# Graph layers and LSTM on one core: the second weight product of the graph layers as one plain float32 product

## The chip, the cores and the metric

The kernel runs on 1 core of a Trainium2 chip. The metric is the device time of one execution in microseconds (us); less is better. Engines are named as in the profile: PE is TensorE (PEld its weight loads), ACT ScalarE, DVE VectorE, POOL GpSimd, SP SyncE. A time in the text without a unit is a place in the span, in us from its start.

## The reference

The inputs are x (32 graphs, 256 nodes, 128 features), an adjacency matrix adj (256 x 256) and weights; everything is float32. The reference has two blocks, each behind a LayerNorm and with a residual. Cut to what matters:

```python
h = jnp.maximum(_layernorm(x, axis=-1), 0.0)
x = x + _L0_gnn_ref(h, adj, ...)          # aggregation, W1, batch norm, relu, W2, batch norm
h = jnp.maximum(_layernorm(x, axis=-1), 0.0)
x = x + _L1_gnn_ref(h, adj, ...)

# _L1_gnn_ref: two graph layers, then LSTMs
h = jax.nn.relu(jnp.einsum('ts,bsh->bth', adj, x @ Wg0 + bg0))
h = jax.nn.relu(jnp.einsum('ts,bsh->bth', adj, h @ Wg1 + bg1))
for p in range(1, MAX_SKIP + 1):          # MAX_SKIP = 4
    nw = Tv // p
    wins = h[:, :nw * p, :].reshape(Bv * nw, p, Hd)
    last = _lstm_last(Wih[p - 1], Whh[p - 1], bih[p - 1], bhh[p - 1], wins)
    idx = jnp.arange(nw) * p + (p - 1)
    h = h.at[:, idx, :].set(last.reshape(Bv, nw, Hd))
```

The change is in the product `h @ Wg1` of the second of these two graph layers.

## The kernel before

**Two ways to multiply.** The kernel has a split product and a plain one. In the split one each operand is held as a head (the value rounded to the chip's rounded float32 type, `F32R`) and a tail (the value less the head), and three matmuls are added up in PSUM: head x head, head x tail, tail x head (the helper `three`, L474 to L476). Each tail costs a pass: ScalarE writes the head out of PSUM, VectorE reads PSUM again and subtracts the head. The plain one is a single matmul on `F32` tiles; it stands in the early aggregations (L498), the early products (L510) and the second product of the first block (L608, L621).

**Stages.** 0 to about 65 us: aggregation and first product of the first block. To about 100: its second product. To 206: the graph layers, this change's place. From 206 to the end at 464: the LSTM steps, and the rows written out.

**The graph layers.** The 32 graphs are 4 chunks i of 8 graphs; a chunk has two halves k of 4 graphs, 1024 columns in two PSUM banks (c = 0, 1). For each half:

1. rows: GpSimd computes the LayerNorm from statistics by VectorE (`next_stats`), ScalarE writes the head s_hi (L861), VectorE the tail s_lo (L1192);
2. `aggregate_rows`: 24 matmuls of 256 columns with adj into banks 2k, 2k+1;
3. ScalarE and VectorE take the aggregate out (`aggregated_head`, `aggregated_tail`), ScalarE seeds banks 4+2k, 5+2k with the bias (`seed_1`), and `first_weights` adds the product with Wg0, 6 matmuls of 512 columns. Its relu is r;
4. r leaves PSUM: `first_weights_head` on ScalarE (r_hi, L1053), `first_weights_tail` on VectorE (r_lo, L1438). Then `seed_2` writes the second bias into the same banks;
5. `second_weights` on TensorE (L692 to L694): for each of 8 blocks of 128 columns the block of r is the stationary operand and Wg1, 128 columns, the moving one. It is a split product: 24 matmuls, 4 blocks to a bank;
6. ScalarE and VectorE take the result out as s_hi and s_lo (L1077, L1447), and `second_aggregate` multiplies with adj once more (24 matmuls of 256 columns); h_hi and h_lo (L1082, L1453) go to the LSTM.

Between them stand the transposes of the residual rows (`rows_ahead`, L631, 8 transposes), which VectorE adds to x_row (`add_rows`, L1393). Only behind that can `next_stats` take the next statistics.

**What sets the order.** It is written out by hand, one program for each engine; engines meet at semaphores, and each engine works strictly in its program's order. Chunk 0 is interleaved with the end of the first block; chunks 1 to 3 go by `graph_layers`: TensorE runs first_weights of both halves, then both second_weights back to back, then both second_aggregates. Waits that matter here: `second_weights` waits for r_tail, bank by bank, and for x1_ready (the bank's rows added); `seed_2` waits for r_tail; `second_aggregate` waits for seeded_2 and, every two graphs, for u_tail (step 6); the ScalarE head of the next rows (`next_rows`) waits for h_ps, the end of the second_aggregate that reads the same half of s_hi. `add_rows` and the tails share VectorE in the order of `graph_layers` there.

Of the kernel before, what the change touches and what calls it, by code (L numbers as in the profile page):

```python
# [13 lines left out]
F32 = mybir.dt.float32  # L14
F32R = mybir.dt.float32r
ALU = mybir.AluOpType
# [7 lines left out]
def gnn_lstm_kernel(nc, x, adj, W1, b1, g1, be1, W2, b2, g2, be2,  # L24
# [23 lines left out]
    with ctx:  # L48
# [9 lines left out]
        def at(name, shape, dt, offset):  # L58
            return nc.alloc_sbuf_tensor_at(name, shape, dt, offset=base + offset)
# [35 lines left out]

        s_hi = at("s_hi", [P, 2, GC], F32R, AT_S)
        s_lo = at("s_lo", [P, 2, GC], F32R, AT_S + 8 * KIB)
        r_hi = at("r_hi", [P, 2, GC], F32R, AT_R)
        r_lo = at("r_lo", [P, 2, GC], F32R, AT_R + 8 * KIB)
        gate = at("gate", [P, SLOTS, GATES, BANK], F32, AT_Y)  # L100

        st1 = at("st1", [P, HH, 2 * NG, 6], F32, AT_R + 15 * KIB)
# [14 lines left out]
        def sb(name, shape, dt=F32):  # L117
            t = at(name, shape, dt, small["at"])
            small["at"] += -(-row_bytes(shape) // 32) * 32
            return t  # L120
# [2 lines left out]
        ident_r = sb("ident_r", [P, P], F32R)  # L123
        adj_hi = sb("adj_hi", [P, TT, N], F32R)
        adj_lo = sb("adj_lo", [P, TT, N], F32R)
        wg_hi = sb("wg_hi", [P, 2, P], F32R)
        wg_lo = sb("wg_lo", [P, 2, P], F32R)
        bias_rows = sb("bias_rows", [P, 2, N])
        vec = sb("vec", [P, ROWS])
        lbias = sb("lbias", [P, SKIP * GATES])  # L130
# [20 lines left out]
        def sem(name):  # L151
            return ctx.enter_context(nc.semaphore(name))
# [35 lines left out]
        y_ready, y_ps, x1_ready = sem("y_ready"), sem("y_ps"), sem("x1_ready")  # L188
        n_ready, n_head, n_tail = sem("n_ready"), sem("n_head"), sem("n_tail")
        agg2_ps, agg2_head, agg2_tail = (sem(n) for n in ("agg2_ps", "agg2_head", "agg2_tail"))  # L190
        r_ps, r_head, r_tail = sem("r_ps"), sem("r_head"), sem("r_tail")
        u_ps, u_head, u_tail = sem("u_ps"), sem("u_head"), sem("u_tail")
        h_ps, h_head, h_tail = sem("h_ps"), sem("h_head"), sem("h_tail")
        gates_ps = sem("gates_ps")
# [276 lines left out]
        def _(pe):  # L471
# [201 lines left out]
            def first_weights(i, k):  # L673

                pe.wait_ge(seeded_1, 2 * i + k + 1)
                for c in range(2):
                    pe.wait_ge(agg2_tail, 2 * (2 * i + k) + c + 1)
                    dst = ps[:, 4 + 2 * k + c, :]
                    cols = slice(c * BANK, (c + 1) * BANK)
                    three(dst, wg_hi[:, 0, :], wg_lo[:, 0, :], s_hi[:, k, cols], s_lo[:, k, cols],  # L680
                          False, True).then_inc(r_ps, 1)

            def second_weights(i, k, rows_too):

                if rows_too:
                    pe.wait_ge(x1_ready, 2 * i + 5 + k + 1)
                for n in range(GB * TT):
                    if n % 4 == 0:
                        pe.wait_ge(r_tail, 2 * (2 * i + k) + n // 4 + 1)
                    cols = slice(n // TT * N + n % TT, (n // TT + 1) * N, TT)  # L690
                    dst = ps[:, 2 * k + n // 4, (n % 4) * P:(n % 4 + 1) * P]
                    pe.matmul(dst, r_hi[:, k, cols], wg_hi[:, 1, :], start=True, stop=False, skip_group_check=True)  # L692
                    pe.matmul(dst, r_hi[:, k, cols], wg_lo[:, 1, :], start=False, stop=False, skip_group_check=True)  # L693
                    last = pe.matmul(dst, r_lo[:, k, cols], wg_hi[:, 1, :], start=False, stop=True, skip_group_check=True)  # L694
                    if n % 4 == 3:
                        last.then_inc(u_ps, 1)

# [144 lines left out]
        def _(act):  # L842
# [203 lines left out]
                for c in range(2):  # L1046
                    act.activation(s_hi[:, k, c * BANK:(c + 1) * BANK], ps[:, 2 * k + c, :], ACT.Copy).then_inc(agg2_head, 1)

            def first_weights_head(i, k):

                for c in range(2):
                    act.wait_ge(r_ps, 2 * (2 * i + k) + c + 1)
                    act.activation(r_hi[:, k, c * BANK:(c + 1) * BANK], ps[:, 4 + 2 * k + c, :], ACT.Relu).then_inc(r_head, 1)  # L1053

            def seed(layer, k, done):

# [10 lines left out]

            def seed_2(i, k):

                act.wait_ge(r_tail, 2 * (2 * i + k + 1))  # L1070
                seed(1, k, seeded_2)

            def second_weights_head(i, k):
# [15 lines left out]
            def graph_layers(i, more, batch_too, aggregated):  # L1089
                if not aggregated:  # L1090
                    aggregated_head(i, 0)
                seed_1(i, 0)
                aggregated_head(i, 1)
                seed_1(i, 1)
                for k in range(2):
                    first_weights_head(i, k)
                seed_2(i, 0)
                second_weights_head(i, 0)
                seed_2(i, 1)
                if batch_too:  # L1100
                    batchnormed(i + 3, 0)
                second_weights_head(i, 1)
                for k in range(2):
                    if more:
                        normalise_2(i + 1, k, ACT_TILES)
                    if batch_too and k == 0:
                        batchnormed(i + 3, 1)
                    if more:
                        next_rows(i + 1, k)
                    layers_head(i, k)  # L1110
# [24 lines left out]
            normalise_2(0, 1, ACT_TILES)  # L1135
            rows_head(normed2, FIRST_TILES + 2, 1)
            batchnormed(2, 1)
            first_weights_head(0, 0)
            batchnormed(3, 0)
            aggregated_head(0, 1)  # L1140
            seed_1(0, 1)
            seed_2(0, 0)
            second_weights_head(0, 0)
            first_weights_head(0, 1)
            batchnormed(3, 1)
            normalise_2(1, 0, ACT_TILES)
            next_rows(1, 0)
# [24 lines left out]
        def _(dve):  # L1172
# [180 lines left out]

            split(adj_hi[:, :, :], adj_lo[:, :, :], adj_t[:, :, :])
            dve.wait_ge(ld_w, 48)
            split(wg_hi[:, :, :], wg_lo[:, :, :], raw_g[:, :, :])

            def lstm_tail(n, bank):
                dve.wait_ge(wl_head, n + 1)
# [70 lines left out]
                    dve.tensor_tensor(s_lo[:, k, cols], ps[:, 2 * k + c, :], s_hi[:, k, cols].bitcast(F32),  # L1430
                                      ALU.subtract).then_inc(agg2_tail, 1)

            def first_weights_tail(i, k):

                for c in range(2):
                    cols = slice(c * BANK, (c + 1) * BANK)
                    dve.wait_ge(r_head, 2 * (2 * i + k) + c + 1)
                    dve.scalar_tensor_tensor(out=r_lo[:, k, cols], in0=ps[:, 4 + 2 * k + c, :], scalar=0.0,  # L1438
                                             in1=r_hi[:, k, cols].bitcast(F32), op0=ALU.max,
                                             op1=ALU.subtract).then_inc(r_tail, 1)  # L1440

            def second_weights_tail(i, k):

                for c in range(2):
# [17 lines left out]
            def graph_layers(i, more, rows_too, aggregated):  # L1462
                if not aggregated:
                    aggregated_tail(i, 0)
                if more:
                    next_stats(i + 1, 0)
                aggregated_tail(i, 1)
                if rows_too:
                    add_rows(i + 2, 0, 0)
                first_weights_tail(i, 0)  # L1470
                if rows_too:
                    add_rows(i + 2, 1, 2)
                first_weights_tail(i, 1)
                if more:
                    next_stats(i + 1, 1)
                for k in range(2):
                    second_weights_tail(i, k)
                for k in range(2):
                    if more:
                        rows_tail(normed2, FIRST_TILES + 2 * i + 3 + k, k)  # L1480
                    layers_tail(i, k)
# [12 lines left out]
            add_rows(1, 1, 6)  # L1494
            rows_tail(normed2, FIRST_TILES + 2, 1)
            add_rows(2, 0, 0)
            first_weights_tail(0, 0)
            next_stats(1, 0)
            aggregated_tail(0, 1)
            second_weights_tail(0, 0)  # L1500
            add_rows(2, 1, 2)
            first_weights_tail(0, 1)
            next_stats(1, 1)
            rows_tail(normed2, FIRST_TILES + 3, 0)
            layers_tail(0, 0)
# [187 lines left out]
```

## Time and profile before

| | us |
|---|---|
| runs of the kernel, median of 3 | 469.05 (466.9 to 469.42) |
| the profiled execution | 465.9 |
| its span | 464.1 |
| PE busy | 433.1 (93%) |
| PEld busy | 367.6 (79%) |
| DVE busy | 359.2 (77%) |
| ACT busy | 316.7 (68%) |
| POOL busy | 89.7 (19%) |

PE and PEld are two rows of one engine: a weight load runs beside the matmul ahead of it. The duration of a matmul is its latency, and matmuls overlap, so what one costs in a row of its kind is the distance from the start of one to the start of the next. A wait is given with the engine that released it.

### The profile page before, as it was taken

What the parts mean: (1) busy time and instruction counts of PE and PEld (TensorE: products, weight loads), DVE (VectorE), ACT (ScalarE), POOL (GpSimd) and SP (SyncE); (2) the same over time, 40 slices, a digit from 0 to 9 for tenths busy, and PEclk for the clock granted to TensorE, in tenths of its full rate; (3) what the DMA queues carried; (4) which work ended last, traced back from release to release, by engine and by line L of the source; (5) the groups of instructions that cost most, each with busy time, mean ns of one, the idle gap of its engine ahead of it and who ended that gap; (6) DMA issues with size and microseconds to landing.
All of it is one profiled execution on the core that took longest, in us unless ns stands there. A gap on an engine that the chain in (4) does not pass through costs nothing.

```text
span 464.1 us, 6611 instructions
## 1 busy us (share of the span) xinstructions
PE 433.1 (93%) x2337; PEld 367.6 (79%) x2337; DVE 359.2 (77%) x762; ACT 316.7 (68%) x529; POOL 89.7 (19%) x194
## 2 busy tenths in 40 slices
PE   4999988978797999999899999999999999999994
PEld 3767863447697989898688888999999998888784
DVE  6997977778775786747999887787768886877575
ACT  3867749736776687859998876676767665644553
POOL 4999100006475728000000000000000000000000
PEclk9999999995999999999999999999999999999997
DMA  8900000000000000000000000000000010101103
GB/s 260 313 7 1 1 0 1 0 1 0 1 1 1 1 1 2 1 0 1 1 0 1 1 1 0 1 0 2 1 1 19 27 45 2 45 22 48 47 23 90
DMA packets 17301, 11.30 MB, mean 24 GB/s; under 512 B 587, under 2 KB 17142, under 8 KB 17270
## 3 DMA queue, kind: packets, MB, share of 16 engines
q1 hardware_dynamic: 17270, 10.90, 8.1%
q8 instruction: 18, 0.29, 0.3%
q14 instruction: 13, 0.11, 0.1%
HBM read 6.71 MB, written 4.19 MB: 23 GB/s over the span
## 4 chain that ended last, share of the span: by engine, by line
PE 72%; POOL 10%; DVE 10%; ACT 6%; issue 1%; DMA 1%; POOLq 0%; ACTq 0%; DVEq 0%
PE ps L474 20%; PE ps L475 20%; PE ps L476 20%; PE ps L608 5%; POOL normed L415 4%; POOL lnt L443 2%; PE ps L693 1%; PE ps L694 1%; PE ps L692 1%; PE ps L809 1%; POOL normed L436 1%; POOL rstd L429 1%; DVE h_lo L1556 1%; DVE gate L1649 1%; DVE gate L1536 1%
## 5 line engine op out<-in xcount | busy, mean ns | idle before, releaser
L1037 ACT ACTIVATE gate<-ps,lbias 128x512 f32<-128x512 f32 (+2 forms) x248 | 144.9, 657 | 69.5 <-PE ps L476 66.7
L474 PE MATMUL ps<-h_hi,wl_hi 128*128 128x512 f32 (+3 forms) x256 | 94.5, 369 | 1.3 <-DVE h_lo L1556 1.3
L475 PE MATMUL ps<-h_lo,wl_hi 128*128 128x512 f32 (+3 forms) x256 | 93.9, 367 | 0.0
L476 PE MATMUL ps<-h_hi,wl_lo 128*128 128x512 f32 (+3 forms) x256 | 93.8, 366 | 0.0
L474 PEld LDWEIGHTS ps<-h_hi,wl_hi 128*128 128x128 f32 x256 | 48.4, 189 | 9.6 <-DVE h_lo L1556 2.0
L1651 DVE TENSOR_TENSOR gate<-gate 128x512 f32<-128x512 f32 (+2 forms) x35 | 21.3, 610 | 42.5 <-ACT gate L1037 42.5
L476 PEld LDWEIGHTS ps<-h_hi,wl_lo 128*128 128x128 f32 x256 | 48.4, 189 | 6.9
L475 PEld LDWEIGHTS ps<-h_lo,wl_hi 128*128 128x128 f32 x256 | 48.4, 189 | 6.2
L474 PE MATMUL ps<-mid_hi,wl_hi 128*128 128x512 f32 (+3 forms) x148 | 53.2, 359 | 0.0
L476 PE MATMUL ps<-mid_hi,wl_lo 128*128 128x512 f32 (+3 forms) x148 | 52.2, 353 | 0.0
L475 PE MATMUL ps<-mid_lo,wl_hi 128*128 128x512 f32 (+3 forms) x148 | 52.1, 352 | 0.0
L1536 DVE TENSOR_TENSOR gate<-gate 128x512 f32<-128x512 f32 (+2 forms) x68 | 42.3, 622 | 0.0
L474 PE MATMUL ps<-adj_hi,s_hi 128*128 128x256 f32 x128 | 37.5, 293 | 4.1 <-DVE s_lo L1192 3.3
L476 PE MATMUL ps<-adj_hi,s_lo 128*128 128x256 f32 x128 | 36.7, 287 | 0.0
L475 PE MATMUL ps<-adj_lo,s_hi 128*128 128x256 f32 x128 | 36.7, 287 | 0.0
L415 POOL TENSOR_SCALAR normed<-x_row,rstd,shift 128x128 f32<-128x128 f32 x72 | 34.1, 493 | 1.0
L996 ACT ACTIVATE gate<-cell 128x512 f32<-128x512 f32 (+2 forms) x55 | 31.2, 568 | 1.8 <-DVE cell L1664 1.6
L474 PEld LDWEIGHTS ps<-mid_hi,wl_hi 128*128 128x128 f32 x148 | 27.9, 188 | 3.4 <-DVE mid_lo L1556 0.4
L476 PEld LDWEIGHTS ps<-mid_hi,wl_lo 128*128 128x128 f32 x148 | 27.8, 188 | 3.2
L475 PEld LDWEIGHTS ps<-mid_lo,wl_hi 128*128 128x128 f32 x148 | 27.9, 188 | 2.9
L474 PEld LDWEIGHTS ps<-adj_hi,s_hi 128*128 128x128 f32 x128 | 25.0, 195 | 4.9 <-DVE s_lo L1192 3.7
L608 PE MATMUL ps<-z,w_t 128*128 (+1 forms) x56 | 24.3, 594 | 2.7 <-ACT z L976 2.7
(190 smaller groups left out, 924.6 us busy)
## 6 DMA issues: line engine op xcount, KB each, us to landing
out_dram<-x_row SPq DMA_DIRECT2D x16, 256.0 KB, 2.3
x_row<-in_x_dram SPq DMA_DIRECT2D x3, 1024.0 KB, 10.4
raw_l<-in_L_gnn_Wih_dram SPq DMA_DIRECT2D x4, 256.0 KB, 6.6
raw_l<-in_L_gnn_Whh_dram SPq DMA_DIRECT2D x3, 256.0 KB, 5.1
x_row<-in_x_dram SPq DMA_DIRECT2D x2, 256.0 KB, 3.8
x_row<-in_x_dram SPq DMA_DIRECT2D x1, 512.0 KB, 5.5
raw_a<-in_adj_dram SPq DMA_DIRECT2D x1, 256.0 KB, 2.7
raw<-in_L_gnn_W_dram SPq DMA_DIRECT2D x2, 128.0 KB, 7.2
```

The lines of the kernel that those rows point to most:

```text
L415: last = pool.tensor_scalar(dst[:, k, t, b, :], x_row[:, g * GB + b, t, :], rstd_[:, m:m + 1], shift_[:, m:m + 1], ALU.mult, ALU.add)
L429: link(pool.tensor_tensor(root_, v, minus_half, ALU.pow))
L436: last = pool.tensor_scalar(normed[:, k, 0, b, :], x_row[:, g * GB + b, 0, :], rstd1[:, c, m:m + 1], shift1[:, c, m:m + 1], ALU.mult, ALU.add)
L443: link(pool.tensor_tensor(half_r, v4, powers[:, 0:v4.shape[-1]], ALU.pow))
L474: pe.matmul(dst, w_hi, m_hi, start=start, stop=False, skip_group_check=True)
L475: pe.matmul(dst, w_hi, m_lo, start=False, stop=False, skip_group_check=True)
L476: return pe.matmul(dst, w_lo, m_hi, start=False, stop=stop, skip_group_check=True)
L608: last = pe.matmul(ps[:, 4 + 2 * k + c, :], w2_t[:, hh, :], z1[:, hh, 2 * i + k, c * BANK:(c + 1) * BANK], start=hh == 0, stop=hh == HH - ...
L996: act.activation(gate[:, u % SLOTS, 2, 0:cols], cell_of(c, n), ACT.Tanh).then_inc(tc_ready, 1)
L1037: act.activation(gate[:, u % SLOTS, f, 0:cols], ps[:, bank_of(u, f), 0:cols], ACT.Tanh if f == 2 else ACT.Sigmoid, bias=lbias[:, col:col + ...
L1536: return count(dve.tensor_tensor(o_, o_, tc_, ALU.mult))
L1651: dve.tensor_tensor(i_, i_, g_, ALU.mult)
```

## The change

The tiles r_hi and r_lo become one `F32` tile r_t, and ScalarE's pass (`first_weights_head`, now `first_weights_out`) writes it with the relu as before. VectorE's `first_weights_tail` goes, with its 8 calls. `second_weights` makes one plain matmul for each block in place of three. What waited for r_tail (second_weights and seed_2) waits for r_sb, which ScalarE's pass signals. Wg1 is kept whole (wg_1, one copy); the head and the tail of the weights are made for Wg0 alone. The core of the diff:

```diff
-        r_hi = at("r_hi", [P, 2, GC], F32R, AT_R)
-        r_lo = at("r_lo", [P, 2, GC], F32R, AT_R + 8 * KIB)
+        r_t = at("r_t", [P, 2, GC], F32, AT_R)
...
-                        pe.wait_ge(r_tail, 2 * (2 * i + k) + n // 4 + 1)
+                        pe.wait_ge(r_sb, 2 * (2 * i + k) + n // 4 + 1)
                     cols = slice(n // TT * N + n % TT, (n // TT + 1) * N, TT)
                     dst = ps[:, 2 * k + n // 4, (n % 4) * P:(n % 4 + 1) * P]
-                    pe.matmul(dst, r_hi[:, k, cols], wg_hi[:, 1, :], start=True, stop=False, skip_group_check=True)
-                    pe.matmul(dst, r_hi[:, k, cols], wg_lo[:, 1, :], start=False, stop=False, skip_group_check=True)
-                    last = pe.matmul(dst, r_lo[:, k, cols], wg_hi[:, 1, :], start=False, stop=True, skip_group_check=True)
+                    last = pe.matmul(dst, r_t[:, k, cols], wg_1[:, :], start=True, stop=True)
...
-            def first_weights_head(i, k):
+            def first_weights_out(i, k):
...
-                    act.activation(r_hi[:, k, c * BANK:(c + 1) * BANK], ps[:, 4 + 2 * k + c, :], ACT.Relu).then_inc(r_head, 1)
+                    act.activation(r_t[:, k, c * BANK:(c + 1) * BANK], ps[:, 4 + 2 * k + c, :], ACT.Relu).then_inc(r_sb, 1)
...
-                act.wait_ge(r_tail, 2 * (2 * i + k + 1))
+                act.wait_ge(r_sb, 2 * (2 * i + k + 1))
...
-            split(wg_hi[:, :, :], wg_lo[:, :, :], raw_g[:, :, :])
+            split(wg_hi[:, :], wg_lo[:, :], raw_g[:, 0, :])
+            dve.tensor_copy(wg_1[:, :], raw_g[:, 1, :])
...
-            def first_weights_tail(i, k):
-
-                for c in range(2):
-                    cols = slice(c * BANK, (c + 1) * BANK)
-                    dve.wait_ge(r_head, 2 * (2 * i + k) + c + 1)
-                    dve.scalar_tensor_tensor(out=r_lo[:, k, cols], in0=ps[:, 4 + 2 * k + c, :], scalar=0.0,
-                                             in1=r_hi[:, k, cols].bitcast(F32), op0=ALU.max,
-                                             op1=ALU.subtract).then_inc(r_tail, 1)
...
-                first_weights_tail(i, 0)
                 if rows_too:
                     add_rows(i + 2, 1, 2)
-                first_weights_tail(i, 1)
```

TensorE's program at the first group of the second weight product (chunk 0, half 0), before; each row is a matmul with its tiles, moving operand first:

```order
L476 MATMUL ps<-adj_hi,s_lo 128x256
L733 MATMUL ps<-wl_hi,ident_r 128x512 x2
L692 MATMUL ps<-wg_hi,r_hi 128x128
L693 MATMUL ps<-wg_lo,r_hi 128x128
L694 MATMUL ps<-wg_hi,r_lo 128x128
```

These three matmuls stand 8 times in a row before the first weight product of half 1 (s_hi, wg_hi). The same place after, where wg_100 is the new wg_1 and x8 stands for eight in a row:

```order
L476 MATMUL ps<-adj_hi,s_lo 128x256
L731 MATMUL ps<-wl_hi,ident_r 128x512 x2
L692 MATMUL ps<-wg_100,r_t 128x128 x8
L474 MATMUL ps<-s_hi,wg_hi 128x512
L475 MATMUL ps<-s_lo,wg_hi 128x512
```

So 24 matmuls of a group have become 8, and the neighbours are the same; the same holds for all 8 groups. VectorE's program of chunk 0 before, from the rows of chunk 2, half 0, that are added (x_row) to the tail h_lo of chunk 0:

```order
L1393 TENSOR_TENSOR x_row<-ps,x_row 128x2x4x128
L1438 SCALAR_TENSOR_TENSOR r_lo<-ps,r_hi 128x512 x2
L1200 BN_STATS lnst<-x_row 128x6 x8
L1430 TENSOR_TENSOR s_lo<-ps,s_hi 128x512 x2
L1447 TENSOR_TENSOR s_lo<-ps,s_hi 128x512 x2
L1393 TENSOR_TENSOR x_row<-ps,x_row 128x2x4x128
L1438 SCALAR_TENSOR_TENSOR r_lo<-ps,r_hi 128x512 x2
L1200 BN_STATS lnst<-x_row 128x6 x8
L1192 SCALAR_TENSOR_TENSOR s_lo<-normed_62,s_hi 128x1024
L1453 SCALAR_TENSOR_TENSOR h_lo<-ps,h_hi 128x256x4
```

And after:

```order
L1392 TENSOR_TENSOR x_row<-ps,x_row 128x2x4x128
L1198 BN_STATS lnst<-x_row 128x6 x8
L1429 TENSOR_TENSOR s_lo<-ps,s_hi 128x512 x2
L1437 TENSOR_TENSOR s_lo<-ps,s_hi 128x512 x2
L1392 TENSOR_TENSOR x_row<-ps,x_row 128x2x4x128
L1198 BN_STATS lnst<-x_row 128x6 x8
L1190 SCALAR_TENSOR_TENSOR s_lo<-normed_62,s_hi 128x1024
L1443 SCALAR_TENSOR_TENSOR h_lo<-ps,h_hi 128x256x4
```

The two pairs r_lo are gone. The statistics (BN_STATS) stand directly behind the rows that are added (x_row). In chunk 1 two such pairs go from behind two additions, in chunks 2 and 3 four passes in a row go; nothing else has moved on VectorE, and the order on ScalarE, GpSimd and SyncE is the same as before.

## Rows read from the trace of the kernel before

**Rows 1.** The page, parts 1 and 4 of the whole execution.

```profile
PE 433.1 (93%) x2337; PEld 367.6 (79%) x2337; DVE 359.2 (77%) x762; ACT 316.7 (68%) x529; POOL 89.7 (19%) x194
...
PE 72%; POOL 10%; DVE 10%; ACT 6%; issue 1%; DMA 1%; POOLq 0%; ACTq 0%; DVEq 0%
```

**Rows 2.** Windows: us from:to, length, busy us (instructions) by engine, granted clock, DMA.

```profile
110.00:122.00 12.00, 8.96 (x48) 8.11 (x48) 7.93 (x17) 6.86 (x11) 7.33 (x18) 0.81 0.00 0
122.00:206.00 84.00, 79.61 (x617) 76.53 (x618) 59.42 (x112) 59.01 (x89) 37.20 (x96) 1.00 0.00 1
```

**Rows 3.** Timeline, PE: start us, us, what, in brackets idle before it.

```profile
142.53 1.12 PE L631 MATMUL ps<-ident,y_col 128*128 128x128 f32 x8
...
145.40 0.38 PE L474 MATMUL ps<-adj_hi,s_hi 128*128 128x256 f32 x1 [1.74 <-DVE s_lo L1192]
```

**Rows 4.** Groups by line and form: count | busy us, mean ns | idle before.

```profile
L692 PE MATMUL ps<-wg_hi,r_hi 128*128 128x128 f32 x64 | 17.6, 276 | 0.0
...
L498 PE MATMUL ps<-ahat_t,s_t 128*128 128x256 f32 x48 | 13.4, 441 | 0.8 <-ACT s_t L884 0.8
...
L608 PEld LDWEIGHTS ps<-z,w_t 128*128 128x128 f32 x56 | 10.6, 190 | 15.9 <-issue 15.9
```

**Rows 5.** Timeline, PE, where groups of the second weight product start and end.

```profile
125.94 0.22 PE L692 MATMUL ps<-wg_hi,r_hi 128*128 128x128 f32 x1
...
136.73 0.34 PE L474 MATMUL ps<-adj_hi,s_hi 128*128 128x256 f32 x1
...
174.04 0.22 PE L692 MATMUL ps<-wg_hi,r_hi 128*128 128x128 f32 x1
...
179.64 0.33 PE L474 MATMUL ps<-adj_hi,s_hi 128*128 128x256 f32 x1
```

**Rows 6.** Timeline, weight loads of the plain early aggregation.

```profile
26.88 3.21 PEld L498 LDWEIGHTS ps<-ahat_t,s_t 128*128 128x128 f32 x15 [0.24 <-issue]
```

**Rows 7.** Groups by line, VectorE, 60 to 206 us.

```profile
L1438 DVE SCALAR_TENSOR_TENSOR r_lo<-ps,r_hi 128x512 fp32r<-128x512 f32 x16 | 10.2, 683 | 1.3 <-ACT r_hi L1053 1.3
```

**Rows 8.** Timeline, DVE, ahead of the second product of the first layers.

```profile
75.09 1.22 DVE L1368 COPY z<-ps 128x1024 f32 x1 [2.46 <-PE ps L608]
```

**Rows 9.** Timeline, DVE, chunk 0.

```profile
129.17 1.29 DVE L1447 TENSOR_TENSOR s_lo<-ps,s_hi 128x512 fp32r<-128x512 f32 x2 [1.57 <-ACT s_hi L1077]
131.29 1.22 DVE L1393 TENSOR_TENSOR x_row<-ps,x_row 128x1024 f32<-128x1024 f32 x1 [0.83 <-PE ps L631]
132.43 1.28 DVE L1438 SCALAR_TENSOR_TENSOR r_lo<-ps,r_hi 128x512 fp32r<-128x512 f32 x2
133.63 1.64 DVE L1200 BATCH_NORM_STATS2 lnst<-x_row 128x6 f32<-128x128 f32 x8
135.30 1.23 DVE L1192 SCALAR_TENSOR_TENSOR s_lo<-normed,s_hi 128x1024 fp32r<-128x1024 f32 x1
```

**Rows 10.** Timeline, ACT, chunks 0 and 2.

```profile
134.21 1.06 ACT L861 ACTIVATE s_hi<-normed 128x1024 fp32r<-128x1024 f32 x1 [0.90 <-PE ps L476]
...
143.03 1.06 ACT L861 ACTIVATE s_hi<-normed 128x1024 fp32r<-128x1024 f32 x1 [1.33 <-POOL normed L415]
...
175.68 0.59 ACT L1077 ACTIVATE s_hi<-ps 128x512 fp32r<-128x512 f32 x1
...
185.70 1.06 ACT L861 ACTIVATE s_hi<-normed 128x1024 fp32r<-128x1024 f32 x1
```

**Rows 11.** Timeline, DVE, chunk 2.

```profile
169.42 1.63 DVE L1200 BATCH_NORM_STATS2 lnst<-x_row 128x6 f32<-128x128 f32 x8
...
177.03 1.31 DVE L1447 TENSOR_TENSOR s_lo<-ps,s_hi 128x512 fp32r<-128x512 f32 x2
```

**Rows 12.** Timeline, POOL, first operation of three LayerNorms.

```profile
135.35 1.25 POOL L394 TENSOR_TENSOR lnt<-lnst 128x8 f32<-128x8 f32 x1 [2.41 <-DVE lnst L1200]
...
171.14 0.21 POOL L394 TENSOR_TENSOR lnt<-lnst 128x8 f32<-128x8 f32 x1 [7.85 <-DVE lnst L1200]
...
177.62 0.21 POOL L394 TENSOR_TENSOR lnt<-lnst 128x8 f32<-128x8 f32 x1
```

More of the change, by code:

```diff
@@ L125, in gnn_lstm_kernel @@
         adj_lo = sb("adj_lo", [P, TT, N], F32R)
-        wg_hi = sb("wg_hi", [P, 2, P], F32R)
-        wg_lo = sb("wg_lo", [P, 2, P], F32R)
+        wg_hi = sb("wg_hi", [P, P], F32R)
+        wg_lo = sb("wg_lo", [P, P], F32R)
+        wg_1 = sb("wg_1", [P, P])
         bias_rows = sb("bias_rows", [P, 2, N])
@@ L190, in gnn_lstm_kernel @@
         agg2_ps, agg2_head, agg2_tail = (sem(n) for n in ("agg2_ps", "agg2_head", "agg2_tail"))
-        r_ps, r_head, r_tail = sem("r_ps"), sem("r_head"), sem("r_tail")
+        r_ps, r_sb = sem("r_ps"), sem("r_sb")
         u_ps, u_head, u_tail = sem("u_ps"), sem("u_head"), sem("u_tail")
@@ L679, in first_weights @@
                     cols = slice(c * BANK, (c + 1) * BANK)
-                    three(dst, wg_hi[:, 0, :], wg_lo[:, 0, :], s_hi[:, k, cols], s_lo[:, k, cols],
+                    three(dst, wg_hi[:, :], wg_lo[:, :], s_hi[:, k, cols], s_lo[:, k, cols],
                           False, True).then_inc(r_ps, 1)
@@ L1095, in graph_layers @@
                 for k in range(2):
-                    first_weights_head(i, k)
+                    first_weights_out(i, k)
                 seed_2(i, 0)
@@ L1137, in _ @@
             batchnormed(2, 1)
-            first_weights_head(0, 0)
+            first_weights_out(0, 0)
             batchnormed(3, 0)
@@ L1143, in _ @@
             second_weights_head(0, 0)
-            first_weights_head(0, 1)
+            first_weights_out(0, 1)
             batchnormed(3, 1)
@@ L1496, in _ @@
             add_rows(2, 0, 0)
-            first_weights_tail(0, 0)
             next_stats(1, 0)
@@ L1501, in _ @@
             add_rows(2, 1, 2)
-            first_weights_tail(0, 1)
             next_stats(1, 1)
```

## The prediction

> **What bounds the kernel now.** First the page: TensorE is busy 93% of the span and holds 72% of the chain that ended last [rows 1]. A share of the whole span says nothing about one stage, so next comes the table by stretches: the change touches 122 to 206 us, four chunks of the graph layers; the 258 us of LSTM work behind them and the 122 us ahead of them keep their instructions. Within 122 to 206 us TensorE is busy 79.6 of 84 us, at the full granted clock (1.00, the 2.4 GHz level) [rows 2]. So in these chunks time taken from TensorE comes off the end, except around its waits. These are the third thing to look for, in TensorE's timeline: the longest is the 1.74 us before 145.40, for s_lo of VectorE [rows 3].
>
> **What a weight product costs now.** One product of a 128x128 block of r with Wg1 is three matmuls, 64 records on each of three lines (L692 is shown), so 64 products in 8 groups (chunk 0 to 3, half 0 and 1) of 8 [rows 4]. The mean of 0.28 us is the latency of one; the pace is what counts. The pair of groups of chunk 2 starts at 174.04 and the next thing at 179.64, that is 5.60 us for 48 matmuls, 0.117 us each [rows 5]. It is 2.80 us a group. 128 columns at 2.4 GHz are 0.053 us, so it isn't the streaming that sets 0.117; matmuls with 256 columns follow each other at the same pace (136.73 to 142.53, 48 of them, 0.121 us), and so do the transposes with 128 columns (8 in 1.12 us, the last one about 0.28 long: 0.120 us) [rows 3, 5]. What is common to all three is one load of 128 weight columns a matmul, which overlaps its neighbours.
>
> **What it costs after.** A plain float32 product leaves two records: 7 groups of 4 products on L608 give 56, 24 products on L498 give 48 [rows 4]. With 256 columns 15 loads of such records, 0.19 us each (the mean of L608's), take 3.21 us: (3.21 - 0.19)/14 = 0.216 us from one to the next [rows 4, 6]. So a record streams at 0.84 ns a column, twice the time of a rounded one, and its load of 0.19 us lies under the one before it. For 128 columns that makes 0.107 us of streaming, under the 0.120 us at which loads go. No row shows a plain product with 128 columns. Its record is bounded below by 0.117 (loads, transposes) and above by 0.216 (the next larger plain product), or, were the load not hidden at all, 0.19 + 0.107 = 0.30. I take 0.119, next to the rows with 128 columns, since neither part of it is longer: 16 x 0.119 = 1.90 us a group, 0.90 us less than 2.80.
>
> The Trainium skill, FP8 and Floating Point Precision, section TensorE Precision Notes, counts true float32 as four passes, against three matmuls here; by passes alone the change would lose a third. The trace agrees with the four (two records of double length) and shows that passes are not what a block of 128 columns pays for.
>
> **The path, chunk by chunk.** ScalarE's pass stays as long as it was (0.6 us for half a group, L1053, same shape). VectorE loses 16 passes of 0.683 us [rows 7]. Nothing is added but one copy of a 128x128 weight, where the split of both weights becomes half as wide: three short operations for two, and VectorE then waits 2.46 us for TensorE at 75.09 [rows 8]; I cost it at nothing, and without that cover at 0.2 us.
>
> *Chunk 0, to 145.40.* The group at 125.94 is behind TensorE's own matmuls, not behind a wait: it ends 0.90 earlier. The transposes behind it then end at 130.36 instead of 131.26; VectorE takes them when it is free, after 129.17 + 1.29 = 130.46, 0.80 earlier than 131.29; then r_lo (132.43) is gone, and the statistics start 0.80 + 1.20 = 2.0 us earlier than 133.63 [rows 9]. But TensorE's second aggregation also ends only 0.90 earlier, and s_hi at 134.21 waits for that (it reads what s_hi overwrites), so s_lo at 135.30 ends at 136.53 - 0.90 = 135.63. By then TensorE has been through the second group (in front of 136.73) and saved 1.80: it would be ready at 134.93, and waits 0.9 us [rows 5, 9, 10]. That group gives nothing here. From there everything on TensorE is 0.90 early, the second aggregation of half 1 ends at 142.7 - 0.90 = 141.8 (the 142.7 is the start of the transposes at 142.53 and the latency of the matmul ahead of them), and s_hi of the next rows, until now at 143.03 for GpSimd, which ends 2.0 us earlier with its statistics, starts at 141.9 behind TensorE [rows 3, 10]. So TensorE resumes at 145.40 - 1.15. Term: -1.15.
>
> *Chunks 1, 2 and 3.* Each has its two groups back to back (5.60 us, [rows 5]), the inputs are there: ScalarE has made r of half 1 before half 0 is through. 5.60 - 32 x 0.119 = 1.79 each, if what follows is ready. The second aggregation needs the tail of the first half bank: in chunk 2 ScalarE starts that copy at 175.68 behind its seed, VectorE does the tail at 177.03 today only because statistics stand ahead of it; both the r tails before are gone, so it can start at 176.30 and end at 177.0. TensorE wants it at 179.64 - 1.79 = 177.85 [rows 5, 10, 11]. Slack 0.9 us. In chunk 3 the same, in chunk 1 0.3 us. Term: 3 x -1.79 = -5.37.
>
> *GpSimd.* It takes 6.48 us for the LayerNorm of a half (171.14 to 177.62) [rows 12]. In chunk 2 both halves now stand back to back: the statistics of the first end 1.15 + 1.79 = 2.94 us earlier [rows 11], so GpSimd goes from 168.20 to 168.20 + 2 x 6.48 = 181.16. s_hi of that half would start at 185.70 - 1.15 - 2 x 1.79 = 180.97 by TensorE's end [rows 10], and is 0.3 us late with ScalarE's 0.1 us of reaction. Between nothing (VectorE and TensorE have some slack behind it) and 0.3 I take a term of +0.1.
>
> Sum: -1.15 - 5.37 + 0.1 = -6.4 us. Chunk 3 ends at 206.38 - 6.4, and the LSTM stage is shifted as a whole: its first unit waits for nothing of the last chunk, and the waits behind it (h_lo) shift with TensorE.
>
> The profiled execution took 465.9 us, 1.8 beside its span of 464.1; it becomes 459.5. The three runs have a median of 469.05, 3.15 us more than the profiled one, with 466.9 to 469.42. I put the same difference on the median: 469.05 - 6.4 = 462.6 us.
>
> **Rivals.**
>
> A: *a plain record of 128 columns costs as much as one of 256*, 0.216 us, because its load isn't hidden under so short a matmul. It decides from 0.175 us a record on (2.80/16). Then a group takes 3.46 us, 0.66 more. Chunk 0: +1.32 on TensorE, of which 0.25 were waited anyway (s_hi at 143.03, where TensorE alone would have let it go at 142.7 + 0.1): +1.1; chunks 1 to 3: 3 x 1.32 = 4.0. Together +5.1: 474.1 us, slower. For it: no row has the shape. Against it: the rounded records of 128 columns (0.053 us of streaming) hide their load down to 0.117 from one to the next, and the plain ones of 256 hide it whole [rows 4, 6]. The Trainium skill, TensorE: Matmul & The Clock Gate, Part 3, says that a weight load overlaps matmuls in flight only where the row group differs, and here all use the whole array; with the 107 ns for a load of 128 columns that follow from its section LDWEIGHTS (loading the stationary operand), each record would be 107 + 107 = 214 ns, an estimate close to this rival. By it, rounded matmuls of 256 columns would also pace at 214 ns; the rows have 121, so the trace does not agree.
>
> B: *GpSimd or the copies behind take over.* One LayerNorm, that at 135.35, took 1.25 us for its first operation where others take 0.21 [rows 12]. If that comes twice in chunk 2, 2.1 us are lost there: gain 4.3, 464.8 us. For it: the halves would stand back to back with no slack. Against: it was one of six.
>
> C: *the clock falls.* TensorE waits 0.9 us at 135 us where it did not wait before, and once more before 144. Between 110 and 122 us, behind a stretch with waits, its mean was 0.81, so a part of those 12 us went at the level of 1.2 GHz, about 0.19 x 2 x 12 = 4.6 us [rows 2]. As much at half clock here would lose 2.3 us: gain 4.1, 465.0 us. Against: the wait of 1.74 us before 145.40 cost no clock (1.00).
>
> D: *nothing is left*: a record costs about 0.17 us, and only VectorE's share in chunk 0 comes through, 0.2 us: 468.8.
>
> **Chances.** Forecast 0.80, A 0.07, B 0.08, C 0.03, D 0.02. A measurement of this kernel tells 0.5%, 2.3 us, from no change: the forecast, B and C are faster by more (0.91), D is the same (0.02), A slower (0.07). The range: at a pace of 0.115 and with every slack kept 6.9 us, and the runs scatter by 2.5 us, so 459.6 at the low end; B and C with as much scatter give 465.6 at the high end. A stays outside.
>
> **What would show it.** The line of the second weight product has 128 records at a pace near 0.12 us in its timeline, a chunk's pair lasts 3.8 us instead of 5.60; a pace over 0.175 is A. TensorE waits about 0.9 us for s_lo ahead of the aggregation after the second group of chunk 0, and its wait before the next (now 145.40) stays near 1.5 us. From the end of chunk 0 the shift is 1.15 us, at each of the three later chunk ends 1.8 us more, and none is added in the LSTM stage. If the shift stops growing in chunk 2 and s_hi waits for GpSimd there, it is B. A granted clock under 1.00 between 122 and 206 us is C.

## The result, and the profile after

The changed kernel took 462.22 us (median of 4 runs, 460.79 to 462.53), the kernel before 468.38 us (4 runs, 466.9 to 469.42). The ratio is 0.987, with a 95% interval of 0.984 to 0.990: it is faster, by 4.6 to 7.4 us. The forecast was 462.6 us and faster. The profiled execution took 460.79 us with a span of 458.9, where that of before took 465.9 with 464.1; so between the two profiles 5.2 us have to be found, while the forecast had 6.4.

The page of the changed kernel, parts 1 and 4, against [rows 1]:

```profile
PE 427.2 (93%) x2273; PEld 361.3 (79%) x2273; DVE 349.2 (76%) x747; ACT 315.4 (69%) x529; POOL 90.6 (20%) x194
...
PE 71%; DVE 11%; POOL 8%; ACT 6%; issue 2%; DMA 1%; POOLq 0%; ACTq 0%; DVEq 0%
```

TensorE is 64 records (2337 - 2273) and 5.9 us of busy time shorter, VectorE 10.0 us. That the two losses of busy time differ is the first thing to see: the gain is near TensorE's and well under VectorE's. Which of them made it, the experiments have to say. The shares of the whole span don't tell why; the stretches do. Windows of the changed kernel, with the columns of [rows 2]:

```profile
110.00:122.00 12.00, 9.12 (x48) 8.26 (x48) 7.95 (x18) 6.86 (x11) 7.64 (x18) 0.79 0.00 0
122.00:206.00 84.00, 77.90 (x578) 73.61 (x579) 51.33 (x98) 62.90 (x96) 37.94 (x96) 1.00 0.01 1
```

The granted clock is 1.00 in the four chunks, as before. (The second window now holds 5 us of the LSTM stage.) The line of the second weight product, grouped by form, answers to [rows 4]:

```profile
L692 PE MATMUL ps<-wg,r_t 128*128 128x128 f32 x128 | 15.8, 281 | 0.0
L692 PEld LDWEIGHTS ps<-wg,r_t 128*128 128x128 f32 x128 | 15.8, 196 | 0.3
```

It has the 128 records that were forecast. Their mean of 281 ns is again a latency; the pace stands in TensorE's timeline, which answers to [rows 3, 5]. Changed kernel, TensorE, the starts and ends of groups and of chunks:

```profile
126.26 2.04 PE L692 MATMUL ps<-wg,r_t 128*128 128x128 f32 x16
...
133.37 2.04 PE L692 MATMUL ps<-wg,r_t 128*128 128x128 f32 x16
135.99 0.38 PE L474 MATMUL ps<-adj_hi,s_hi 128*128 128x256 f32 x1 [0.58 <-DVE s_lo L1190]
...
144.46 0.39 PE L474 MATMUL ps<-adj_hi,s_hi 128*128 128x256 f32 x1 [1.50 <-DVE s_lo L1190]
...
171.16 1.10 PE L692 MATMUL ps<-wg,r_t 128*128 128x128 f32 x8
...
174.84 0.36 PE L474 MATMUL ps<-adj_hi,s_hi 128*128 128x256 f32 x1
...
184.78 0.39 PE L474 MATMUL ps<-adj_hi,s_hi 128*128 128x256 f32 x1 [1.06 <-DVE s_lo L1190]
...
187.75 0.40 PE L474 MATMUL ps<-s_hi,wg_hi 128*128 128x512 f32 x1
...
201.02 0.40 PE L474 MATMUL ps<-h_hi,wl_hi 128*128 128x512 f32 x1
```

Sixteen records take 2.04 us with the latency of the last: (2.04 - 0.28)/15 = 0.117 us from one to the next. The pair of chunk 2 goes from 171.16 to 174.84, 3.68 us, where [rows 5] have 5.60. The ends of chunks 1, 2 and 3 in the kernel before, TensorE:

```profile
170.27 0.40 PE L474 MATMUL ps<-s_hi,wg_hi 128*128 128x512 f32 x1
...
191.21 0.40 PE L474 MATMUL ps<-s_hi,wg_hi 128*128 128x512 f32 x1
...
206.38 0.40 PE L474 MATMUL ps<-h_hi,wl_hi 128*128 128x512 f32 x1
```

Set beside the kernel before, the same instructions start like this; a step is what a row adds to the shift of the row above it:

| place on TensorE | before | after | step | forecast |
|---|---|---|---|---|
| first group of chunk 0 | 125.94 | 126.26 | +0.32 | 0 |
| resumes in chunk 0 after the longest wait | 145.40 | 144.46 | -1.26 | -1.15 |
| chunk 1 ends | 170.27 | 167.41 | -1.92 | -1.79 |
| chunk 2 ends | 191.21 | 187.75 | -0.60 | -1.69 |
| chunk 3 ends | 206.38 | 201.02 | -1.90 | -1.79 |

The steps add up to -5.36 us, and -5.68 without the first row. That first one isn't the change's: the record at 71.24 of before already stands at 71.56 in the profile after, and the changed weight operations on VectorE come behind it, at 72.2. The LSTM stage is 0.2 us longer than before, which leaves the 5.2 of the spans. One chunk of three fails the pattern, and the row with [1.06 <-DVE s_lo L1190] is in it.

The chain that ended last names what stands ahead of that wait. Changed kernel, chain of waits, chunk 2 (start, us, what):

```profile
179.10 3.21 POOL normed L415 x5
182.30 0.02 issue
182.32 0.04 ACTq L858
182.36 0.04 issue
182.41 1.07 ACT s_hi L859
183.47 0.02 issue
183.50 1.24 DVE s_lo L1190
184.73 0.04 issue
184.78 0.39 PE ps L474
```

GpSimd, ScalarE, VectorE and TensorE follow each other with nothing between: GpSimd's end at 182.30 sets 184.78. And GpSimd itself, against [rows 12], in the timeline of the changed kernel:

```profile
168.28 0.21 POOL L394 TENSOR_TENSOR lnt<-lnst 128x8 f32<-128x8 f32 x1 [7.97 <-DVE lnst L1198]
...
172.19 2.60 POOL L415 TENSOR_SCALAR normed<-x_row,rstd,shift 128x128 f32<-128x128 f32 x6
174.75 0.20 POOL L394 TENSOR_TENSOR lnt<-lnst 128x8 f32<-128x8 f32 x1
...
178.65 3.65 POOL L415 TENSOR_SCALAR normed<-x_row,rstd,shift 128x128 f32<-128x128 f32 x6
```

Six tiles of the first half take 2.60 us, six of the second 3.65: one of them lasted 1.49 us instead of 0.45. The halves stand back to back (174.75 has no idle time before it), as they did before (177.62 in [rows 12]). There GpSimd was through at 184.15 and ScalarE took s_hi at 185.70 [rows 10], so it had 1.5 us to spare; now TensorE comes earlier and nothing absorbs the long operation.

### The profile page after: what moved, and what is told of

Its sections match the earlier page's. It is cut to its first block, busy times and chain, and to the rows that moved or that the text cites. A ratio compares the mean times of both kernels' runs of the same rounds, so it can differ in the third digit from the quotient of the medians.

```text
span 458.9 us, 6468 instructions
## 1 busy us (share of the span) xinstructions
PE 427.2 (93%) x2273; PEld 361.3 (79%) x2273; DVE 349.2 (76%) x747; ACT 315.4 (69%) x529; POOL 90.6 (20%) x194
## 4 chain that ended last, share of the span: by engine, by line
PE 71%; DVE 11%; POOL 8%; ACT 6%; issue 2%; DMA 1%; POOLq 0%; ACTq 0%; DVEq 0%
PE ps L474 20%; PE ps L475 20%; PE ps L476 20%; PE ps L608 5%; POOL normed L415 4%; PE ps L692 2%; PE ps L807 2%; PE ps L498 1%; ACT s_hi L859 1%; DVE s_lo L1190 1%; POOL lnt L443 1%; POOL lnt L402 1%; DVE h_lo L1542 1%; DVE gate L1635 1%; DVE gate L1522 1%
## 5 line engine op out<-in xcount | busy, mean ns | idle before, releaser
L415 POOL TENSOR_SCALAR normed<-x_row,rstd,shift 128x128 f32<-128x128 f32 x72 | 35.1, 503 | 1.0
L1190 DVE SCALAR_TENSOR_TENSOR s_lo<-normed,s_hi 128x1024 fp32r<-128x1024 f32 x12 | 14.9, 1240 | 15.8 <-ACT s_hi L859 15.8
```

What stands on the lines that cost most here:

```text
L415: last = pool.tensor_scalar(dst[:, k, t, b, :], x_row[:, g * GB + b, t, :], rstd_[:, m:m + 1], shift_[:, m:m + 1], ALU.mult, ALU.add)
L1190: dve.scalar_tensor_tensor(out=s_lo[:, k, :], in0=src[:, k, :, :, :].rearrange("p t b d -> p (t b d)"), scalar=0.0, in1=s_hi[:, k, :].bitc ...
```

## The experiments

Two theories were to be told apart. T: TensorE's eight weight loads less in a group carry the gain, VectorE's passes little. V: the tail passes that VectorE lost, and the waits for them, carry it. Beside these: whether the 1.06 us in chunk 2 come again, and what removes them; and whether the plain product pays elsewhere. Each group of four kernels shared a chip; the kernel before took 467.62 us on the first and 466.96 on the second. A ratio is that to the kernel before on the same chip, with its 95% interval.

**The changed kernel again**, on the first chip, as the base of the three that follow.

> The changed kernel once more, beside the others of this chip. Theory (TensorE's 8 matmuls less a group carry the gain, VectorE's passes only a part of chunk 0): again about 6 us under the kernel before, with 5.2 to 5.7 us of it between 122 and 206 us. If GpSimd's long operation at 178 us (one of 1.5 us where the others take 0.45) is chance, the wait for s_lo before the last aggregation of chunk 3's rows is near 0.1 us this time in place of 1.06, and the gain of chunk 2 is 1.6 us in place of 0.6.

It took 460.81 us (460.6 to 462.09), ratio 0.986 [0.982, 0.990]. From 135.99 on TensorE's timeline has the same waits within 0.1 us: 0.58 at 135.99, 1.50 at 144.45, 1.14 at 184.84, and GpSimd's long six tiles in chunk 2 once more. These belong to the program and not to one execution. (The wait at 122.8 differs: 1.80 us instead of 1.44, as TensorE came to it earlier.)

**The plain product, with VectorE's tail pass kept and waited for.** Against the changed kernel:

```
+    def first_weights_tail(i, k):        # VectorE, as before
+        ... dve.wait_ge(r_sb, ...)
+        dve.scalar_tensor_tensor(out=r_lo[...], in0=ps[...], in1=r_t[...], ...).then_inc(r_tail, 1)
-                        pe.wait_ge(r_sb, 2 * (2 * i + k) + n // 4 + 1)
+                        pe.wait_ge(r_tail, 2 * (2 * i + k) + n // 4 + 1)
```

> The plain product, but VectorE still makes r_lo (read by nothing) and TensorE and the seed still wait for it. Theory: TensorE's share alone. A pair of groups lasts 3.8 us as in the changed kernel; in chunk 0 the statistics start only 0.8 us earlier than before, so chunk 0 gives 0.8 us in place of 1.25, and in chunk 1 the tail of the second product is late by some 0.4 us. About 0.8 us over the changed kernel: 463 us, 5 us under the kernel before. Rival (VectorE's passes and the waits for them are half of the gain): 465.5 us or more.

It took 464.85 us (463.68 to 465.99, 9 runs), ratio 0.994 [0.992, 0.996]: 4.0 us behind the changed kernel, 2.8 ahead of the one before. The theory had 0.8 us behind the changed kernel, so it missed by 3.2, and the time lies nearer to the rival's 465.5 us than to 463. Between the two profiles (spans 461.9 and 458.8) 3.1 us can be found. TensorE's timeline of this kernel:

```profile
144.61 0.38 PE L475 MATMUL ps<-adj_hi,s_hi 128*128 128x256 f32 x1 [1.84 <-DVE s_lo L1191]
...
146.01 0.41 PE L476 MATMUL ps<-adj_lo,s_hi 128*128 128x256 f32 x1
146.22 0.41 PE L477 MATMUL ps<-adj_hi,s_lo 128*128 128x256 f32 x1
...
149.08 0.40 PE L475 MATMUL ps<-s_hi,wg_hi 128*128 128x512 f32 x1
...
158.14 0.35 PE L475 MATMUL ps<-adj_hi,s_hi 128*128 128x256 f32 x1 [0.45 <-DVE s_lo L1447]
...
167.47 0.39 PE L475 MATMUL ps<-adj_hi,s_hi 128*128 128x256 f32 x1 [0.47 <-DVE s_lo L1191]
```

and its window behind the first of these waits:

```profile
144.60:148.40 3.80, 3.79 (x19) 3.79 (x20) 2.64 (x9) 0.53 (x1) 0.95 (x5) 0.55 0.00 0
```

with the same window of the changed kernel, run again:

```profile
144.40:148.40 4.00, 3.95 (x29) 3.78 (x30) 2.82 (x10) 1.34 (x3) 1.09 (x6) 1.00 0.00 0
```

*Chunk 0* loses 0.4 us up to 144.61, as expected. *Behind the wait of 1.84 us* matmuls of 256 columns are 0.21 us apart instead of 0.12, at a granted clock of 0.55: nearly all of the stretch is at the level of 1.2 GHz. The 24 matmuls last 4.47 us up to 149.08, where they last 2.98 in the changed kernel (144.45 to 147.43): 1.5 us. This is rival C of the prediction, in a kernel where VectorE's passes stretch the wait. *Chunk 1* loses 1.4 us between the start of its pair and its end, 0.4 of it expected. Half of it goes at 158.14 (the pair lasts 4.38 us up to there instead of 3.68), where VectorE is late with the tail of the second product. The other half goes at 167.47: behind it stand six tiles of GpSimd that last 3.58 us, one of them 1.42 instead of 0.45. So without the clock the profile would still be 1.6 us behind the changed kernel, twice what was expected. No trace tells why the median lies another 0.9 us further behind than the profile does.

**The tail pass gone, three rounded matmuls kept.** Against the kernel before, with VectorE's function and its calls removed; the third matmul reads r_hi a second time, so the tail of r is left out of the product:

```
-                    last = pe.matmul(dst, r_lo[:, k, cols], wg_hi[:, 1, :], start=False, stop=True, ...)
+                    last = pe.matmul(dst, r_hi[:, k, cols], wg_hi[:, 1, :], start=False, stop=True, ...)
```

> The three rounded matmuls stay, VectorE's tail pass goes; the third matmul reads r_hi in place of r_lo, so the tail of r is left out of the product. Theory: only chunk 0 gives something, 0.25 us (there s_hi waits for GpSimd at 143.03, and TensorE would let it go at 142.8); a pair of groups stays at 5.60 us; 468.1 us. Rival (VectorE's passes are half of the gain): 465.5 us, with the chunks 1 to 3 shorter too.

It took 467.29 us (466.04 to 467.46, 10 runs), ratio 0.9988 [0.997, 1.001]: 0.3 us, within the interval of nothing. TensorE's timeline of it, the pair of chunk 1:

```profile
153.47 0.22 PE L692 MATMUL ps<-wg_hi,r_hi 128*128 128x128 f32 x1
...
159.06 0.33 PE L474 MATMUL ps<-adj_hi,s_hi 128*128 128x256 f32 x1
```

The pair lasts 5.59 us as in the kernel before, although nobody waits for VectorE. The 0.25 us expected in chunk 0 are there: TensorE resumes at 145.81 behind a wait of 1.50 us instead of 1.74, 22.66 us after the start at 123.15, where the kernel before has 22.89 (122.51 to 145.40). So V falls as a cause by itself. But T isn't all of it either: the two halves of the change give 0.3 and 2.8 us alone and 6.8 together (467.62 - 460.81). With the shorter products TensorE catches up with VectorE, and the passes that cost 0.3 us before then cost 4.0 by the medians and 3.1 by the profiles, 1.5 of these by the clock and about 0.7 at GpSimd's long tiles. The saving needs both edits.

**The first weight product plain as well** (512 moving columns), which takes the tail pass of the aggregate away too:

```
-                    three(dst, wg_hi[:, :], wg_lo[:, :], s_hi[:, k, cols], s_lo[:, k, cols],
-                          False, True).then_inc(r_ps, 1)
+                    pe.matmul(dst, wg_0[:, :], s_t[:, k, cols], start=False, stop=True,
+                              skip_group_check=True).then_inc(r_ps, 1)
```

> The first weight product, with 512 moving columns, is plain as well: 4 records of 0.43 us (1.72 us a half) for 6 matmuls of 0.233 us (1.40 us), and VectorE's tails of the aggregate go. Theory (a plain record costs the larger of a load, 0.12 us, and its streaming, 0.84 ns a column): 0.32 us more a half on TensorE, a part of it in waits that are there (0.71 us for the seed in chunks 2 and 3), and the wait of 0.72 us for s_lo in chunk 1 goes; about 0.9 us slower than the changed kernel, 463.1 us. Rival (a plain product pays wherever it takes a tail pass away): 460 us or less.

It took 461.18 us (460.3 to 461.98), ratio 0.986 [0.982, 0.990], a tie with the changed kernel; 463.1 was expected, 460 or less by the rival, and it is neither. Its timeline on TensorE, first weight product of chunk 1 and, behind the end of chunk 2, of chunk 3:

```profile
148.00 1.88 PE L679 MATMUL ps<-s_t,wg 128*128 128x512 f32 x4
149.72 0.51 PE L630 MATMUL ps<-ident,y_col 128*128 128x128 f32 x3
...
187.00 1.88 PE L679 MATMUL ps<-s_t,wg 128*128 128x512 f32 x4
```

Four records take 1.72 us (148.00 to 149.72), 0.43 each; the six rounded matmuls in their place take 1.49 (128.06 to 129.55 in the changed kernel). So the product itself is 0.23 us dearer a group, where 0.32 was expected. What the expectation missed is what the lost pass frees: GpSimd starts the back to back LayerNorms of chunk 2 at 167.23 instead of 168.27, and the wait of 1.14 us there is gone, although one of its twelve tiles is long again (3.59 us for the last six). From the end of chunk 1 to that of chunk 2 the kernel is 1.07 us faster than the changed one, dearer products included; over all eight groups these cost 8 x 0.23 = 1.8 us, and by the tie of the medians the waits removed are worth about as much.

**Two tiles less for GpSimd.** In chunk 3's rows ScalarE normalises three tiles of eight instead of two, and GpSimd five:

```
-                normalise(normed2, ..., FIRST_TAILS + g)
+                normalise(normed2, ..., FIRST_TAILS + g, ACT_TILES + (g >= NG - 2))
-                        normalise_2(i + 1, k, ACT_TILES)
+                        normalise_2(i + 1, k, ACT_TILES + (i + 1 == CHUNKS - 1))
```

> The changed kernel, but of the LayerNorm rows of chunk 3 ScalarE takes 3 tiles of 8 a half in place of 2, and GpSimd 5 in place of 6. Theory (in chunk 2 GpSimd, with both halves back to back and one operation of 1.5 us in place of 0.45, makes s_hi late, and that is why chunk 2 gave 0.6 us in place of 1.8): GpSimd ends 2 x 0.44 us earlier, the wait of 1.06 to 1.14 us for s_lo before the last aggregation of chunk 3's rows falls to 0.2 us or less, the span falls by 0.9 us to 457.9 us. Rival (the wait is ScalarE's or VectorE's own): the wait stays at 1.1 us or grows by the 0.43 us that ScalarE gets more.

It took 461.18 us (460.21 to 461.25), ratio 0.986 [0.984, 0.989]; the changed kernel on the same chip, run a third time, 461.95 (461.36 to 462.43), ratio 0.989 [0.986, 0.991]. These intervals overlap, so the 0.8 us rest on the profiles more than on the times. Its timeline, TensorE in chunk 2:

```profile
185.40 0.39 PE L474 MATMUL ps<-adj_hi,s_hi 128*128 128x256 f32 x1 [0.33 <-DVE s_lo L1190]
```

and GpSimd:

```profile
179.64 3.27 POOL L415 TENSOR_SCALAR normed<-x_row,rstd,shift 128x128 f32<-128x128 f32 x5
```

The wait falls from 1.13 us (third run) to 0.33, and the same two places of TensorE, 168.77 and 188.38, lie 19.61 us apart instead of 20.34 in the changed kernel's first profile. The long operation stays (3.27 us for five). So the wait was GpSimd's, and two tiles of 0.44 us buy 0.8 of it.

The changed kernel's third run, which this pair is read against, was expected so:

> The changed kernel beside these, for a comparison on one chip: a span of 458.9 us and the wait of 1.1 us for s_lo in chunk 2 once more if the long operation of GpSimd is tied to the program, 457.9 us without it if it is chance.

**Two aggregations plain.** For the rows whose tail TensorE waits for, second half of chunks 0 and 1, the aggregation takes s in one piece, started by ScalarE's pass, and VectorE's tail of them goes. A whole copy of adj is added for it, and GpSimd's statistics tiles move to another place in memory to make room:

```
+            def aggregate_plain(i, k):
+                pe.wait_ge(n_head, FIRST_TILES + 2 * i + k + 2)
+                ...
+                        last = pe.matmul(ps[...], s_t[:, k, rows], adj_f[:, m, :], ...)
```

> The changed kernel, but the aggregations of the rows of half 1 of chunks 0 and 1 are plain too (256 moving columns), so that they start on ScalarE's pass and VectorE's tail s_lo falls away in front of them; TensorE waits for it 1.5 us there. Theory (a plain record of 256 columns costs 0.216 us, two of them against three rounded ones of 0.120): each starts 1.25 us earlier and lasts 16 x 0.216 = 3.46 us in place of 2.88, net 0.65 us each, 1.3 us in all: span 457.6 us. Rival (the chain of GpSimd and ScalarE behind, or the clock, eats it): span 458.5 us or more.

It took 460.01 us (459.89 to 460.21), ratio 0.984 [0.982, 0.987], 1.9 below the changed kernel of the same chip. Its timeline, TensorE:

```profile
121.57 3.72 PE L676 MATMUL ps<-adj_f,s_t 128*128 128x256 f32 x16 [0.25 <-ACT s_t L876]
124.94 0.81 PE L747 MATMUL ps<-wl_hi,ident_r 128*128 128x512 f32 x2
...
142.55 0.48 PE L676 MATMUL ps<-adj_f,s_t 128*128 128x256 f32 x1 [0.24 <-ACT s_t L876]
```

The waits of 1.44 and 1.50 us became 0.25 and 0.24, against 3.37 us for 16 plain records where 24 rounded matmuls take 2.97: 0.4 us paid to have 1.2 back, twice. From the start at 110.7 us to the end of chunk 3 TensorE needs 89.02 us instead of 90.38 in the first profile of the changed kernel: 1.4, where 1.3 was expected. The span of 458.4 us is still 0.8 over the expected one, and this lies at the very end: the issue of the last transfer of rows takes SyncE 1.26 us (at 454.05), against 0.37 in the eight profiles without plain aggregations. Why is not known. Here a product that is slower on TensorE pays, because of who is waited for.

**Both of the last two together:**

> Both of the above in one kernel. If they are independent, as they stand in different chunks: span 456.7 us, 2.2 us under the changed kernel's 458.9, and 459 us by the median. If the moved tiles only mend a chance of one operation, 0.9 us less of that.

459.2 us (458.79 to 461.4, 6 runs), ratio 0.983 [0.981, 0.986], the best of all: 2.7 us below the changed kernel of the same chip and 7.8 below the one before. Its chunk 2 waits 0.24 us, and chunk 3 ends at 198.74 instead of 201.02. From 110.6 us on that is 2.2 us less than in the changed kernel's first profile (88.19 against 90.38), as expected, so the two are independent; the last transfer again takes 1.27 us to issue, which puts the span at 457.5 instead of 456.7.

## Why the prediction was right, and where it was off

*The bound.* Right as long as VectorE's passes go too: in chunks 1 and 3, where nothing else came in between, each microsecond of the product came off the end.

*The pace.* Right, and the term that decided between forecast and rival A. 0.119 was forecast within 0.117 to 0.30; 0.117 was measured inside a group, and a pair of 32 takes 3.68 us, 0.115 each. That turns 5.60 - 32 x 0.119 = 1.79 into 1.92 a chunk, and the steps of chunks 1 and 3 are 1.92 and 1.90. A plain record of 128 columns costs what a rounded one costs; that there are two instead of three is the gain. That it is the weight load which sets this pace is the prediction's inference; no run tells it from another cost that each record has. That the records carry the gain is shown by two runs: with the tail pass gone and three matmuls kept the pair stays at 5.59 us; with the tail kept and two records a product 2.8 us are gained. That the rest of the 6.8 us needs the tail pass to go as well stands in the prediction only for chunk 0 and for the slack in chunks 1 to 3; how much it is worth was seen in the runs alone.

*Chunk 0.* -1.26 against -1.15. The chain was the one described: s_hi starts at 133.62 (134.21 - 0.90 + 0.32 = 133.63), s_lo ends at 135.94, TensorE resumes at 135.99. Its wait is shown as 0.58 us where 0.9 was forecast; 0.16 of the difference is the latency of the last matmul, which the idle time leaves out (0.28 - 0.12), the rest that TensorE follows s_lo by 0.05 us now, where behind its own matmuls it followed by 0.2. The next wait is 1.50, as forecast. Here is where VectorE's share comes through, 0.23 us of it in the run without the tail pass.

*GpSimd, the term that was mis-sized.* The prediction put the back to back halves at 168.20 to 181.16 and charged +0.1 us. They ran from 168.28 to 182.30. The first half took the forecast 6.47 us, the second 7.55: the operation of 1.49 us in place of 0.45 accounts for 1.04. Chunk 2 gained 0.60 instead of the 1.92 of its neighbours, so the term is 1.3 us, 1.06 of it the wait and 0.16 the latency hidden before a wait. Rival B had this mechanism, with the long operation of [rows 12] as its reason and twice 1.05 us as its price; one came, on another operation of the LayerNorm (L415 instead of L394), once. The argument against it, "it was one of six", was the step that failed: it took the long operation for a chance event, while all three profiles of the changed kernel have one in that batch. It isn't the one of [rows 12] moved to another place, either. The changed kernel still has a long operation in that LayerNorm, and the kernel before has none in chunk 2. Timeline of GpSimd, the changed kernel, chunk 0:

```profile
134.93 1.06 POOL L401 TENSOR_TENSOR lnt<-lnt 128x8 f32<-128x8 f32 x1
```

and the kernel before, the last tiles of chunk 2:

```profile
181.54 2.61 POOL L415 TENSOR_SCALAR normed<-x_row,rstd,shift 128x128 f32<-128x128 f32 x6
```

With 1.04 less, s_lo would have ended at 183.69, when TensorE was ready at 183.72: the +0.1 was right but for it. Nor was the long operation of chunk 0 free before: s_hi at 143.03 waits for GpSimd [rows 10], and TensorE would have let it go 0.2 us earlier. In the run without the tail passes GpSimd starts earlier and s_hi waits for TensorE there, which gives the 0.23 us.

*The weights.* The two halves of the split and the copy take 0.22 + 0.29 + 0.22 = 0.73 us, where the split of before took 0.29 + 0.42 = 0.71; VectorE still waits 2.52 us for TensorE behind them (2.46 in [rows 8]), so nothing moved, as forecast.

*From the profile to the median.* The forecast carried 3.15 us between profiled execution and median over; after it is 462.22 - 460.79 = 1.43. The smaller gain between the profiles (5.1 us of time instead of 6.4) and this larger one on the way to the median met at 462.2, so the agreement within 0.4 us is partly luck; the interval of 4.6 to 7.4 us holds both. The upper end of the range, 465.6 us, isn't what its sentence says: rivals B and C at 464.8 and 465.0 with a scatter of 2.5 us would give some 467.

*Rival C* did not occur in the profile shown, but it did in others: it was given 0.03, and of the three profiles of the changed kernel one has it, for 1.3 us (below).

## What to carry to other kernels

Cost a product of float32 operands by its records, and a record by the distance to the next one, read from rows of its kind. Here that is the longer of 0.12 us and the streaming of its columns: with 128 moving columns plain (2 x 0.117 us) beats three rounded matmuls (3 x 0.117), with 512 columns it loses (2 x 0.43 against 3 x 0.25), and at 256 (2 x 0.21 against 3 x 0.12) it paid only because it took a tail pass away that TensorE waited for. When a change uses up the slack of an engine that works back to back, count its longest operation in the trace, not its median, and expect that one can fall into a batch that had none. A change with two halves can give far more together than the sum of them, if one half alone runs into the work that the other takes away.

## What the runs showed of the hardware

*The same program is granted two clocks.* Two profiles of the changed kernel differ at 122 us. The first, TensorE and window:

```profile
122.82 0.39 PE L474 MATMUL ps<-adj_hi,s_hi 128*128 128x256 f32 x1 [1.44 <-DVE s_lo L1190]
```

```profile
122.60:127.80 5.20, 4.98 (x40) 4.90 (x41) 4.03 (x12) 3.95 (x7) 1.95 (x8) 1.00 0.00 0
```

The third:

```profile
122.67 0.39 PE L474 MATMUL ps<-adj_hi,s_hi 128*128 128x256 f32 x1 [1.98 <-DVE s_lo L1190]
```

```profile
110.00:122.00 12.00, 8.61 (x48) 7.75 (x48) 7.92 (x17) 6.86 (x11) 7.50 (x18) 0.86 0.00 0
122.60:127.80 5.20, 5.13 (x28) 5.00 (x29) 2.77 (x11) 2.68 (x5) 2.11 (x8) 0.67 0.00 0
```

The third had the higher clock ahead of it (0.86 against 0.79 from 110 to 122 us), so TensorE reached the wait for s_lo earlier and stood there 1.98 us instead of 1.44; behind it the granted clock was 0.67, and the next common point came at 137.33 instead of 135.99, 1.3 us later. The kernel with moved tiles shows the same (1.99 us). Clock won on a stretch that ends in a wait was paid back behind it, here with loss. The second profile of the changed kernel came earlier too (a wait of 1.80 us at 122.83) and lost nothing. From 118 to 206 us, in all ten profiles, waits of 1.84, 1.98 and 1.99 us were followed by a stretch at half clock, those of 1.44 to 1.80 us were not; but neither was the wait of 2.7 us at 71 us in any profile, so its length alone doesn't decide. What does stays open.

*Single GpSimd operations are long, often in the same place of a program.* In chunk 2 a tile takes 1.49 us instead of 0.45, in the same batch in all three profiles of the changed kernel, and one of that batch is long in each of its five variants as well (1.42 to 1.54 us). The kernel before and the one with the tail pass gone, which keep the three matmuls, have none in chunk 2, although their GpSimd program is the same. In the first block the place isn't fixed: between 18 and 42 us two profiles of the same changed kernel have it on different operations. What makes an operation long was not found.
